# Causal attention inside a macaron block: a new order for the row maxima of the upper query tiles, and the place where their halves are combined

## The chip, the core and the metric

The kernel runs on one core of one Trainium2 chip. The metric is the device time of one execution in microseconds (us); less is better. The profile is of one execution, taken by the hardware profiler.

## What is computed

The block is x + 0.5·FFN(LN x), then x + Attention(LN x), then x + 0.5·FFN(LN x) again, on x of 4 x 1024 x 128 in fp32. The change lies in the attention: 16 heads of 64, 1024 tokens, four batches, causal mask.

```python
q = einsum('bsd,dhk->bshk', resid, W_Q)
k = einsum('bsd,dhk->bshk', resid, W_K)
v = einsum('bsd,dhk->bshk', resid, W_V)
scores = einsum('bqhc,bshc->bhqs', q, k) / sqrt(64)
scores = where(causal_mask, -1e6, scores)
probs = softmax(scores, axis=-1)
z = einsum('bhqs,bshc->bqhc', probs, v)
out = einsum('bqhc,chd->bqd', z, W_out) + b_out
```

The softmax needs the maximum of each query's scores over the keys that it may see.

## The kernel before

**The turn.** The function `attention` handles two heads at a time, one above the other on the partitions (64 each). One pair of heads of one batch is a turn; there are 4 batches x 8 pairs = 32 turns, written as a hardware loop over the batches (`Fori(0, B)`) whose body holds 8 turns. In turn u each engine works on the pair u (scores, exponentials, values) and already on the pair u+1 (projections and maxima). The order within the turn is written out by hand, once for each engine (TensorE from L1600, ScalarE from L1352, VectorE from L1204, GpSimd from L1043). Instructions of an engine run in that order, and semaphores tie the engines together.

**Scores.** `scores(u, s)` makes twelve steps S0 to S11 of a turn (`steps`, L907). Each has four groups of matmuls with the keys on the partitions, fp32 split into a high and a low part (L1495, L1497, L1499), the last of them (L1510) subtracting the row maxima, which lie in `QM`. Two mask matmuls (L1503) come in between where the step meets the diagonal. ScalarE then takes the exponential into one of six buffers `Pr` (L1293), GpSimd adds it into `pacc` (L1061; the first step of each half is a copy, L43), and TensorE multiplies it with the values into `zp` (L1523).

**Maxima.** `maximum(u, s, i)` on TensorE (L1460) makes, for one tile of 128 queries and one half of the keys, the scores with the queries on the partitions: a matmul for each head (L1477), w columns wide, and where the tile meets the diagonal, two mask matmuls for each head (L1482). `maximum(u, i)` on VectorE (L1078) reduces both heads at once (L1088), which takes 2w elements. There are twelve of them, M0 to M11, and the list `maxes` (L915) says which tile each is. The first eight (`NM1`) are the upper query tiles 4 to 7, each with two halves of the keys; their results go to `halves`, and one small instruction, the combine (L1095), takes the minimum of the two negated maxima of each tile into `NM[1]`. The last four are the lower query tiles, which have one half, and go straight to `NM[0]`. Later TensorE turns `NM` into rows (`max_rows`, L1457: for NM[0] behind M5 of the next turn, for NM[1] behind M11).

**Banks.** Scores, maxima, the projections of Q and K, and the output take turns on three double banks of PSUM, `sc[0]`, `sc[1]` and `wide`. The list `JOBS` (L929) gives the order of a turn, and each job uses the bank of the job three places ahead of it:

```python
JOBS = ("S2", "S3", "Q", "M0", "S4", "M1", "S5", "M2", "M3", "S6", "M4", "S7", "M5", "M6", "S8", "M7", "S9", "M8",
        "M9", "S10", "M10", "S11", "M11", "O", "S0", "S1", "K")
banks = (sc[0], sc[1], wide)
```

So `banks_free` (L1403) makes S5 wait until VectorE has reduced M0, S7 wait for the reduction of M3, S9 for M6, S11 for M9, M2 for the exponential of S4, M8 for that of S8, and so on. Between the jobs TensorE also does two steps of `values` at a time (after Q, M2, M5, V1, M11 and K), the sums (L1533), the row forms of the maxima and the projection of V (L1446 to L1448; V0 ahead of M6, V1 behind M8).

**VectorE in a turn** (L1208 to L1235): low parts of Q, M0, M1, first step of the inverse of the sums (L1103, which waits for ScalarE's `zinv`, L1283), M2, second step (L1106), M3, third step (L1110), M4 to M7, the combine, M8 to M11, the output added (L1117), the inverse steps of the other half, low parts of K.

**Widths.** In columns, with d for a tile on the diagonal, M0 to M7 are now 512, 128d, 512, 512, 256d, 512, 512d, 384d; M8 to M11 are 512d, 384d, 128d, 256d.

**Ahead of the loop** the same maxima are made once for the first pair (`u is None`), from L1569 on TensorE and L1178 on VectorE, with two banks in turn, between the layer norm of batches 2 and 3.

Of the kernel before, what the change touches and what calls it, by code (L numbers as in the profile page):

```python
# [843 lines left out]
def attention(nc, g, wq, wk, wv, wo, bo, S, routes):  # L844

    with ExitStack() as st:
# [54 lines left out]
        def begins(k, kt):  # L901
# [10 lines left out]

        tiles = [(t, half, min(CH, P * (t + 1) - CH * half)) for t in (*range(QT, ST), *range(QT))
                 for half in range(1 if t < QT else 2)]
        maxes = [tiles[i] for i in (0, 1, 2, 4, 3, 6, 7, 5, 11, 10, 8, 9)]  # L915
        NM1 = 2 * QT
        NMAX = len(maxes)

# [15 lines left out]
        def banks_of(x):  # L934
            return banks[JOBS.index(x) % 3]
# [4 lines left out]
        def uses(order, first, u, x):  # L940
            return first.index(x) + 1 if u is None else u * len(order) + (len(first) + order.index(x) + 1)
# [4 lines left out]
        def wide_count(u, x):  # L946
            return uses(WIDE, FIRST_WIDE, u, x)
# [120 lines left out]
        def _(dve):  # L1068
# [9 lines left out]
            def maximum(u, i):  # L1078

                t, half, w = maxes[i]  # L1080
                out = NM[0][:, t, 0:P:C] if t < QT else halves[:, half, t - QT, :]
                if u is None and i % 2:
                    dve.wait_ge(odd_ready, i // 2 + 1)
                    nc.vector.tensor_reduce(out, sc[1][:, :, 0:w], AX_X, ALU.max, negate=True).then_inc(odd_free, 1)  # L1084
                else:
                    dve.wait_ge(wide_ready, wide_count(u, i))
                    bank = wide if u is None else banks_of(f"M{i}")
                    nc.vector.tensor_reduce(out, bank[:, :, 0:w], AX_X, ALU.max, negate=True).then_inc(wide_free, 1)  # L1088
                if i == NM1 - 1:

                    if u is None:
                        dve.wait_ge(odd_free, NM1 // 2)
                    else:
                        dve.wait_ge(wide_free, wide_count(u, i))
                    nc.vector.tensor_tensor(NM[1][:, :, 0:P:C], halves[:, 0], halves[:, 1], ALU.min).then_inc(nm_ready, 1)  # L1095

            def inverse_sum(u, k, i, s):
# [78 lines left out]
            low(None, "Q1", 0)  # L1176
            low(None, "Q0", 0)
            maximum(None, 0)  # L1178
            maximum(None, 1)
            low_columns(2)  # L1180
            maximum(None, 2)
            maximum(None, 3)
            low_columns(3)
# [20 lines left out]
            with dve.Fori(0, B) as b:  # L1204
                for turn in range(NP):
                    j = turn % 2
                    u = b * NP + turn
# [457 lines left out]
def macaron(nc, x, W_Q, W_K, W_V, W_out, b_out, Wg, W1, b1, W2, b2, Ws1, bs1, Ws2, bs2, out):  # L1665
# [3 lines left out]
    with ExitStack() as st:  # L1669
        g = Ctx(nc, st)  # L1670
        g.n = "g"
        g.resid = g.sb("resid", [P, T, D])
        g.stats = g.sb("stats", [P, T, 6])
        g.xh, g.xl = g.sb("xh", [P, B * S], F32R), g.sb("xl", [P, B * S], F32R)
        g.ident, g.ident_b = g.sb("ident", [P, P]), g.sb("ident_b", [P, P], BF16)
        g.mask = g.sb("mask", [P, P], BF16)
        g.ident_s, g.mask_s = g.sb("ident_s", [P, P], BF16), g.sb("mask_s", [P, P], BF16)
        g.ones, g.eps = g.sb("ones", [P, W_Q.shape[2]]), g.sb("eps", [P, 1])
        NR = Routes.TILES(B * S, E)
        g.rank_i, g.rank = g.sb("rank_i", [P, E], mybir.dt.int32), g.sb("rank", [P, E])  # L1680
        g.number_i = g.sb("number_i", [P, NR], mybir.dt.int32)
        g.tile_no, g.tile_slots = g.sb("tile_no", [P, NR]), g.sb("tile_slots", [P, E])
        g.before = g.sb("before", [P, E, E])
        g.earlier, g.ones_b = g.sb("earlier", [P, P], BF16), g.sb("ones_b", [P, P], BF16)
        g.stage = 0
        g.swapped = g.sem("swapped")


        g.rows_loaded = [g.sem(f"rows_loaded{q}") for q in range(4)]
        g.wg_raw, g.wg_loaded = g.sb("wg_raw", [P, E]), g.sem("wg_loaded")  # L1690
        load_constants(nc, g, x, Wg)
        weights = ExpertWeights(nc, g, W1, b1, W2, b2, Ws1, bs1, Ws2, bs2)
        routes = Routes(nc, g, B * S, E, D)
        sparse_moe(nc, g, True, weights, routes, False)
        g.stage = 1
        attention(nc, g, W_Q, W_K, W_V, W_out, b_out, S, routes)
        g.stage = 2
        sparse_moe(nc, g, False, weights, routes, True, out)
# [22 lines left out]
```

## Time and profile before

| | us |
|---|---|
| median of 3 runs | 1885.53 (1883.22 to 1887.26) |
| profiled execution, its own time | 1887.61 |
| its span in the trace | 1885.6 |
| attention's 32 turns, roughly | 400 to 1536 of the span |
| busy over the span: TensorE, VectorE, ScalarE, GpSimd | 1615.4, 1065.0, 959.3, 1054.0 |

The time of the profiled execution is 2.0 above its span and 2.08 above the median. A busy time is the sum over an engine's instructions; an engine can be busy for a small share and still hold up the others, so the order of the instructions in one turn matters more here than the shares. A row of busy time by stretch has the stretch, its length, then for TensorE, its weight loads, VectorE, ScalarE and GpSimd the busy time and the number of instructions, then TensorE's granted clock as a share of full speed (2.4 GHz), the DMA engines' share and GB/s. Times in the rows are from the start of the span, and "idle before" is the engine's idle time ahead of an instruction, with what ended it.

### The profile page before, as it was taken

Reading aid. Unit: us, or ns where it says so; the run is one execution under the profiler, and the core shown is the slowest. Engines: PE = TensorE matmul, PEld = TensorE weight load, DVE = VectorE, ACT = ScalarE, POOL = GpSimd, SP = SyncE. Lnnn points to the kernel's source line nnn. Section 1 sums busy time; section 2 is a strip of 40 time slices with the busy share of each in tenths; the row PEclk is TensorE's granted clock in tenths of the full one; section 3 lists DMA queues with packets and bytes.
Section 4 is the critical chain, followed back from the end, with each engine's and each line's share of the span. In section 5 each row is a group of like instructions: output and inputs, shape, how many; then the busy total and the mean of one; then the engine's idle time right before and its main releaser. Section 6 shows DMA issues by size and latency. Waiting matters only on the chain. (4 is left out here: it accounts for less than half of the span.)

```text
span 1885.6 us, 33081 instructions
## 1 busy us (share of the span) xinstructions
PE 1615.4 (86%) x11568; PEld 1085.3 (58%) x11568; DVE 1065.0 (56%) x1584; ACT 959.3 (51%) x1539; POOL 1054.0 (56%) x797
## 2 busy tenths in 40 slices
PE   4656997389999999999999999999999976919992
PEld 4445775256566556556556656656656646717771
DVE  5543665665665665665655565555565564616663
ACT  4544775354544544544544544544544544717771
POOL 2572666055665665665655665666566531754663
PEclk9987999579999999999999999999999985959996
DMA  8484772540010010010001001001001001225755
GB/s 233 112 253 156 226 230 95 144 153 30 29 49 26 29 44 33 29 46 29 29 28 49 26 29 49 26 31 48 27 29 48 26 31 50 92 92 178 228 198 142
DMA packets 107949, 160.30 MB, mean 85 GB/s; under 512 B 20452, under 2 KB 83305, under 8 KB 100096
## 3 DMA queue, kind: packets, MB, share of 16 engines
q1 hardware_dynamic: 97792, 141.08, 23.3%
q0 software_dynamic: 9984, 16.96, 2.7%
q8 instruction: 103, 1.69, 0.4%
q14 instruction: 70, 0.57, 0.1%
HBM read 82.59 MB, written 44.38 MB: 67 GB/s over the span
## 5 line engine op out<-in xcount | busy, mean ns | idle before, releaser
L1061 POOL TENSOR_TENSOR pacc<-pacc,Pr 128x768 f32<-128x768 f32 (+3 forms) x320 | 549.0, 1716 | 213.4 <-ACT Pr L1293 198.2
L1293 ACT ACTIVATE Pr<-sc 128x1024 f32<-128x1024 f32 (+1 forms) x322 | 243.6, 767 | 236.8 <-PE sc L1510 236.8
L1523 PE MATMUL zp<-Pr,Vs 128*64 128x512 f32 (+3 forms) x1536 | 290.1, 499 | 0.0
L1088 DVE TENSOR_REDUCE halves<-sc 128x2 f32<-128x1024 f32 (+1 forms) x192 | 209.0, 1088 | 141.7 <-PE sc L1482 87.2
L442 POOL DMA_INDIRECT expert_rows<-yall,ring x184 | 185.2, 1007 | 174.9 <-DVE yall L600 131.6
L571 DVE TENSOR_TENSOR act_l<-act_f,act_h 128x512 fp32r<-128x512 f32 x248 | 171.6, 692 | 156.2 <-ACT act_f L693 156.2
L43 POOL TENSOR_TENSOR pacc<-Pr,ones_g 128x1024 f32<-128x1024 f32 x64 | 121.3, 1895 | 203.5 <-ACT Pr L1293 203.5
L436 POOL DMA_INDIRECT sorted_rows<-rows,slot_i x128 | 133.4, 1042 | 125.1 <-DVE expert_i L559 86.8
L1523 PEld LDWEIGHTS zp<-Pr,Vs 128*64 128x64 f32 x1536 | 93.2, 136 | 145.5 <-issue 120.6
L692 ACT ACTIVATE act_h<-bank,wslot 128x512 fp32r<-128x512 f32 x184 | 127.0, 690 | 61.5 <-PE bank L786 61.4
L1495 PE MATMUL sc<-QH,KH 64*128 64x512 f32 (+3 forms) x644 | 125.6, 386 | 14.2 <-issue 7.0
L693 ACT ACTIVATE act_f<-bank,wslot 128x512 f32<-128x512 f32 x184 | 127.5, 693 | 0.0
L1510 PE MATMUL sc<-QM,ones_r 64*128 64x512 f32 (+3 forms) x644 | 121.8, 375 | 0.0
L1117 DVE TENSOR_TENSOR resid_g<-wide,resid_g 128x1024 f32 (+1 forms) x33 | 40.4, 1225 | 140.8 <-PE wide L1547 140.8
L1497 PE MATMUL sc<-QH,KL 64*128 64x512 f32 (+3 forms) x644 | 109.0, 335 | 0.0
L1499 PE MATMUL sc<-QL,KH 64*128 64x512 f32 (+3 forms) x644 | 108.5, 333 | 0.0
L1477 PE MATMUL sc<-KH,QH 64*128 64x512 f32 (+3 forms) x524 | 107.2, 404 | 1.4 <-DVE NM L1084 0.8
L795 PE MATMUL bank<-act_h,wslot 128*128 128x512 f32 x248 | 104.3, 421 | 0.0
L1293 ACT ACTIVATE Pr<-wide 128x1024 f32<-128x1024 f32 x64 | 65.5, 1024 | 68.0 <-PE wide L1510 68.0
L796 PE MATMUL bank<-act_h,wslot 128*128 128x512 f32 x248 | 98.9, 399 | 0.0
L797 PE MATMUL bank<-act_l,wslot 128*128 128x512 f32 x248 | 98.8, 399 | 0.0
L1266 ACT ACTIVATE Vs<-one 128x512 f32<-128x512 f32 x68 | 40.6, 597 | 103.3 <-PE one L1448 103.2
(221 smaller groups left out, 3681.8 us busy)
## 6 DMA issues: line engine op xcount, KB each, us to landing
wslot<-split_weights SPq DMA_DIRECT2D x47, 1026.5 KB, 5.5
xbh<-xh_g SPq DMA_DIRECT2D x33, 512.0 KB, 3.0
xbl<-xl_g SPq DMA_DIRECT2D x33, 512.0 KB, 3.7
ring<-sorted_rows SPq DMA_DIRECT2D x46, 260.0 KB, 5.6
split_weights<-wslot SPq DMA_DIRECT2D x9, 1024.0 KB, 7.5
sorted_rows<-ring SPq DMA_DIRECT2D x4, 1495.0 KB, 12.4
sorted_rows<-empty SPq DMA_DIRECT2D x1, 5980.0 KB, 19.4
yall<-in_L_ffn_W SPq DMA_DIRECT2D x16, 256.0 KB, 6.7
```

The costliest lines, as they stand in the source:

```text
L43: return nc.gpsimd.tensor_tensor(out, in_, one.to_broadcast(shape), ALU.mult)
L436: nc.gpsimd.indirect_dma_start(X[:], bass.IndirectOffsetOnAxis(ap=slot_i[k][:, t:t + 1], axis=0), rows[:, t, :], None).then_inc(sent[2 * k ...
L442: nc.gpsimd.indirect_dma_start(R[:], bass.IndirectOffsetOnAxis(ap=to, axis=0), yrows[r % 4][:, j, :], None, bounds_check=routes.K * routes ...
L571: nc.vector.tensor_tensor(act_l[:, n % 2, f, :], act_f[:, f, :], f32(act_h[:, n % 2, f, :]), ALU.subtract).then_inc(low_ready, 1)
L692: nc.scalar.activation(act_h[:, s, f, :], hp[f][:], ACT.Silu, bias=b1)
L693: nc.scalar.activation(act_f[:, f, :], hp[f][:], ACT.Silu, bias=b1).then_inc(silu_ready, 1)
L1061: nc.gpsimd.tensor_tensor(old, old, new, ALU.add).then_inc(padd_ready, 1)
L1088: nc.vector.tensor_reduce(out, bank[:, :, 0:w], AX_X, ALU.max, negate=True).then_inc(wide_free, 1)
L1293: nc.scalar.activation(Pr[s % NPR][:, :, 0:w], banks_of(f"S{s}")[:, :, 0:w], ACT.Exp, scale=SCALE).then_inc(p_ready, 1)
L1495: mm(outs[a], KH[slot][h, kk], QH[slot][h, qq], start=True, stop=False)
L1510: last = mm(outs[a], ones_r[h, :], QM[slot][h, qq], start=False, stop=True)
L1523: last = mm(zp[h, q0 - CH * k:CH], Vs[turn // 2 % 2][:, kt, turn % 2 * P + a * C:turn % 2 * P + (a + 1) * C], Pr[s % NPR][:, a, 0:w], star ...
```

## The change

The order of the first eight maxima is altered, for the turns and for the stretch ahead of the loop alike. M0 to M7 become 384d, 512, 512, 256d, 512, 512, 128d, 512d. M8 to M11 stay. In the turns VectorE's combine moves from behind M7 to behind M8; it still waits for the reduction of M7 alone. Ahead of the loop it stays behind M7. Nothing is added or removed, and the order of everything else stays.

```diff
@@ -912,7 +912,7 @@
         tiles = [(t, half, min(CH, P * (t + 1) - CH * half)) for t in (*range(QT, ST), *range(QT))
                  for half in range(1 if t < QT else 2)]
-        maxes = [tiles[i] for i in (0, 1, 2, 4, 3, 6, 7, 5, 11, 10, 8, 9)]
+        maxes = [tiles[i] for i in (5, 0, 2, 3, 4, 6, 1, 7, 11, 10, 8, 9)]
         NM1 = 2 * QT
         NMAX = len(maxes)
@@ -1086,12 +1086,14 @@
                     dve.wait_ge(wide_ready, wide_count(u, i))
                     bank = wide if u is None else banks_of(f"M{i}")
                     nc.vector.tensor_reduce(out, bank[:, :, 0:w], AX_X, ALU.max, negate=True).then_inc(wide_free, 1)
-                if i == NM1 - 1:
+
+
+                if i == (NM1 if u is not None else NM1 - 1):
 
                     if u is None:
                         dve.wait_ge(odd_free, NM1 // 2)
                     else:
-                        dve.wait_ge(wide_free, wide_count(u, i))
+                        dve.wait_ge(wide_free, wide_count(u, NM1 - 1))
                     nc.vector.tensor_tensor(NM[1][:, :, 0:P:C], halves[:, 0], halves[:, 1], ALU.min).then_inc(nm_ready, 1)
```

## Rows read from the trace of the kernel before

**Rows 1.** Busy time by stretch: one turn, and one behind a batch's end
```profile
900.00:935.29 35.29, 34.33 (x290) 21.22 (x290) 20.62 (x24) 17.41 (x27) 22.23 (x15) 1.00 0.09 35
...
949.00:985.00 36.00, 32.01 (x246) 19.98 (x242) 19.84 (x31) 15.45 (x24) 19.06 (x13) 0.91 0.10 36
```

**Rows 2.** Waits of TensorE, 380 to 1526: total us, times, longest
```profile
PE wide L1495 <- DVE halves L1088: 12.6, 32, 0.4
...
PE sc L1495 <- DVE halves L1088: 6.6, 32, 0.2
PE wide L1418 <- DVEq L50: 5.6, 31, 0.3
PE wide L1477 <- ACT Pr L1293: 5.4, 32, 0.2
```

**Rows 3.** Timeline, TensorE, first part of a turn: M0, S4, M1, S5, M3, M4, S7
```profile
899.80 0.50 PE L1477 MATMUL sc<-KH,QH 64*128 64x512 f32 x2
...
900.14 0.40 PE L1495 MATMUL sc<-QH,KH 64*128 64x512 f32 x2
...
901.07 0.22 PE L1477 MATMUL wide<-KH,QH 64*128 64x128 f32 x2
...
901.63 0.45 PE L1495 MATMUL sc<-QH,KH 64*128 64x384 f32 x2 [0.20 <-DVE halves L1088]
...
904.38 0.50 PE L1477 MATMUL wide<-KH,QH 64*128 64x512 f32 x2
...
905.65 0.28 PE L1477 MATMUL sc<-KH,QH 64*128 64x256 f32 x2
...
906.46 0.50 PE L1495 MATMUL wide<-QH,KH 64*128 64x512 f32 x2 [0.40 <-DVE halves L1088]
```

**Rows 4.** Timeline, VectorE, same stretch: M0, two inverse steps, M3, M4
```profile
900.35 1.22 DVE L1088 TENSOR_REDUCE halves<-sc 128x2 f32<-128x1024 f32 x1 [1.20 <-PE sc L1477]
...
902.85 0.70 DVE L1103 SCALAR_TENSOR_TENSOR one<-one,zinv 128x512 f32<-128x512 f32 x1 [0.95 <-ACT zinv L1283]
...
904.59 0.69 DVE L1106 SCALAR_TENSOR_TENSOR one<-one,zinv 128x512 f32<-128x512 f32 x1
...
905.19 1.21 DVE L1088 TENSOR_REDUCE halves<-wide 128x2 f32<-128x1024 f32 x1
...
906.91 0.68 DVE L1088 TENSOR_REDUCE halves<-sc 128x2 f32<-128x512 f32 x1
```

**Rows 5.** Timeline, ScalarE: the exponentials of S4 and of S8
```profile
901.27 1.03 ACT L1293 ACTIVATE Pr<-sc 128x1024 f32<-128x1024 f32 x1 [0.76 <-PE sc L1510]
...
912.99 1.02 ACT L1293 ACTIVATE Pr<-wide 128x1024 f32<-128x1024 f32 x1 [1.13 <-PE wide L1510]
```

**Rows 6.** Timeline, TensorE, second part of the turn: M6, S8, M8
```profile
911.16 0.51 PE L1477 MATMUL sc<-KH,QH 64*128 64x512 f32 x2
...
911.60 0.48 PE L1495 MATMUL wide<-QH,KH 64*128 64x512 f32 x2
...
914.07 0.50 PE L1477 MATMUL wide<-KH,QH 64*128 64x512 f32 x2 [0.16 <-ACT Pr L1293]
```

**Rows 7.** Timeline, M9 (384d): its matmul, the step behind it, its reduction
```profile
917.39 0.44 PE L1477 MATMUL sc<-KH,QH 64*128 64x384 f32 x2
...
917.77 0.42 PE L1495 MATMUL sc<-QH,KH 64*128 64x384 f32 x2
...
918.00 0.96 DVE L1088 TENSOR_REDUCE NM<-sc 128x2 fp32r<-128x768 f32 x1 [0.78 <-PE sc L1482]
```

**Rows 8.** Timeline: GpSimd's copy and add, and the combine, in this turn
```profile
914.17 1.89 POOL L43 TENSOR_TENSOR pacc<-Pr,ones_g 128x1024 f32<-128x1024 f32 x1 [2.31 <-ACT Pr L1293]
914.29 1.80 DVE L1095 TENSOR_TENSOR NM<-halves 128x8 fp32r<-128x8 f32 x1
...
916.14 0.73 POOL L1061 TENSOR_TENSOR pacc<-pacc,Pr 128x256 f32<-128x256 f32 x1
```

**Rows 9.** Timeline, the combine ahead of the loop, with GpSimd idle
```profile
382.33 0.17 DVE L1095 TENSOR_TENSOR NM<-halves 128x8 fp32r<-128x8 f32 x1
```

## The prediction

> **What bounds the kernel now.** I looked first at busy time by stretch, because the change only touches the attention's turns. In a turn TensorE works 34.33 of 35.29 us at a granted clock of 1.00, and no other engine above 22.23 [rows 1]. So a turn is TensorE's work plus its stalls, and as the change removes no matmul, only stalls can go: about 1 us a turn, 32 times. The waits of TensorE say where they are: 32 times 0.39 us for the reduction of M3 (ahead of S7), 32 times 0.21 for that of M0 (ahead of S5), 0.18 for the output's addition (ahead of K), 0.17 for the exponential of S8 (ahead of M8) [rows 2]. These idle times understate: matmuls overlap by their fill time, so I take differences of start times on the timeline instead. Third, I replayed one turn by its timeline, with t counted from the first matmul of M0 at 899.80 [rows 3]. The reader is to see that S5 and S7 start 0.06 behind the end of a reduction (900.35 + 1.22 = 901.57, then 901.63; 905.19 + 1.21 = 906.40, then 906.46) [rows 3, 4].
>
> **Durations.** A reduction takes 1.21 to 1.22 us for 512 columns, 0.96 for 384, 0.68 for 256 [rows 4, 7]. On TensorE, start to start, M0 (512) takes 0.34 [rows 3], M6 (512d, behind other work than scores) 0.44 [rows 6], M9 (384d, likewise) 0.38 [rows 7]: 0.06 for 128 columns, so 256d is 0.33 and 128d 0.27 at such a place. An undivided 512 inside a run of scores is 0.23, from a score pass (0.93 of S4 from 900.14 to 901.07 in four passes [rows 3]).
>
> **Part one, M0 to S5.** M0 is 384d instead of 512. It takes TensorE 0.38, its reduction starts 0.61 after its first matmul and takes 0.96 [rows 7], so it ends at t = 1.57, and S5 may start at 1.63. TensorE itself is ready at 0.38 + 0.93 + 0.23 (S4, then M1 with 512) = 1.54. So S5 starts at 1.63, and it was 1.83: **0.20 gained**, 0.09 of stall left.
>
> **Part two, M3 to S7.** From S5 to M3 nothing changes: 904.38 - 901.63 = 2.75, so M3 starts at 4.38. M3 (256d, behind values) takes 0.33 and S6 0.93, so M4 starts at 5.64 and, being a plain 512 of 0.23, leaves TensorE ready for S7 at 5.87. The reduction of M3: VectorE reaches it behind the second inverse step, which ended at 905.28, t = 5.48; the chain of these steps hangs on ScalarE's work behind S4 (0.95 idle for zinv [rows 4]), which starts 0.04 later now, so 5.52. The reduction starts 0.09 ahead of such an end in the rows (905.19) [rows 4], so 5.43, and takes 0.68 instead of 1.21: 6.11, and S7 at 6.17. It was 906.46 - 899.80 = 6.66: **0.49 gained so far**. The stall was some 0.6 and is 0.30.
>
> Two new near misses in this part. M1's reduction grows from 128 to 512 columns: ready near 1.31 + 0.45, it ends near 2.97, and the first inverse step cannot start before 3.05 + 0.04 anyway, a margin of 0.12. M2 waits for the exponential of S4, which ends at 901.27 + 1.03, t = 2.50, plus 0.04 [rows 5]; M2 would start at 2.60. Both cost nothing, narrowly.
>
> **Part three, M6 to M8.** From S7 to M6 nothing changes (M5 stays 512): 911.16 - 906.46 = 4.70, so M6 starts at 10.87. M6 is 128d and costs 0.27 instead of 0.44, as its 384 columns come to lie elsewhere (the longer M1 and M4 above were paid out of stalls). S8 starts at 11.14, and it was 11.80: **0.66**. M8 waits for the exponential of S8 [rows 5] and keeps its distance from S8, 914.07 - 911.60 = 2.47 [rows 6]: 13.61 instead of 14.27. M7, now 512d, fits in (TensorE is ready near 13.3), and M6's short reduction has long released S9. The gain stays at 0.66.
>
> **Part four, the combine.** It takes 1.80 us now, starts 0.12 after GpSimd's copy and ends within 0.04 of the copy's end (914.17 + 1.89 = 916.06; 914.29 + 1.80 = 916.09), and its like took 0.17 ahead of the loop [rows 8, 9]. It waits for the copy. Today it delays M8's reduction from 914.3 to 916.0; nobody waits for that, since M10 is the next to use the bank. The cover is TensorE's projection of V and the values between M8 and M9, 3.3 us. After the change M8's reduction runs first, from t = 14.28 to 15.49. The copy, tied to S8's exponential, runs from 13.71 to 15.60, the small add (0.73) to 16.4. The combine ends between 15.7 and 16.5, and M9's reduction isn't ready before 918.00 - 0.66, t = 17.54. Gain and loss: 0, and what is late next if that cover goes is S11, which starts 0.06 behind the end of M9's reduction.
>
> The Trainium skill has this as a lock (SBUF — State Buffer, Who interferes with whom): a VectorE instruction with two SBUF inputs and a GpSimd instruction that reads SBUF exclude each other, the later one waiting for the whole of the first. By that rule, too, the combine would wait out one copy or add, and its new place costs nothing; the trace agrees for the old place, with 1.80 beside 0.17.
>
> **Ahead of the loop.** M7 becomes 512d there, with a reduction 0.25 longer and some 0.1 more on TensorE, and the row forms and statistics are queued behind it: 0.4 us lost, once. The columns ahead of it only change places.
>
> **Sum.** 32 x 0.66 = 21.1, less 0.4, gives 20.7 us. The profiled execution took 1887.61 (span 1885.6), so 1866.9 for its like; the median stands 2.08 lower, so 1864.8, forecast as **1865**. At a batch's end the clock falls (0.91 over 36 us [rows 1]) and TensorE's own work is longer there; that is the same before and after to within 1 or 2 us.
>
> **Rivals.**
> 1. *The margins are missed.* The long M1 (0.12) pushes the inverse steps, or M2 waits for S4's exponential. Each 0.1 late goes straight to S7. With 0.25 lost, 0.41 a turn remain: 13 us, 1873. For it: the margins are thin. Against: the chain in front starts from ScalarE and hardly moves.
> 2. *S7's stall goes altogether*, if the narrow reduction runs ahead of an inverse step's end by more than I allow: 0.30 more, 31 us, 1855. Against: VectorE's order is fixed and it shows no idle time between these steps in the rows.
> 3. *The stall only moves*: TensorE arrives earlier at K, at M8, at the sums, and waits there for engines tied to something else. Then 0 to 4 us, 1884. Against: the other engines' work behind M8 is released by TensorE in the same turn, and GpSimd has 13 us idle in one [rows 1].
> 4. *Slower: the combine is starved.* At its new place it comes upon GpSimd's copy, then its small add. If it were passed over until GpSimd falls idle for long, behind the two adds of S10 and S11, M9's reduction and with it S11 would come some 3 us late. It decides once the combine ends later than t = 17.54, and outweighs the gain once it ends later than 18.2. Say 3 us late: 32 x (3 - 0.66) = +75, 1960. Against: S10 comes behind M9 on TensorE, so GpSimd has nothing to run between the small add and S10's exponential, and anything that waits gets its turn near 16.4.
> 5. *Slower by the clock*: a busier TensorE is granted less. A grant of 0.98 would cost 0.02 x 34.33 = 0.69 a turn and eat the gain. At 0.97 it is 1.03, a net +12, 1897. Against: 34.33 busy of 35.29 came with 1.00, and the low value stands where it was less busy, 32.01 of 36 [rows 1].
>
> The Trainium skill (TensorE: Matmul & The Clock Gate, Part 1) says of the clock that activity releases the throttle; by that rule rival 5 costs nothing, and the trace agrees with 1.00 beside 0.91.
>
> **How the numbers follow.** Forecast as replayed, 1861 to 1869: 0.67. Rival 1: 0.14. Rival 2: 0.08. Rival 3: 0.07, of which 0.04 within 0.2% (3.8 us, about what a measurement can tell from no change) and 0.03 beyond. Rivals 4 and 5 together: 0.03, and 0.01 for something else that's slower. Faster: 0.67 + 0.14 + 0.08 + 0.03 = 0.92; same 0.04; slower 0.04. Range: from 0.85 a turn (27 us, part of rival 2) to rival 1's 13 us, 1858 to 1873; that the release lags of 0.06 may vary by 0.05 at two gates (3 us) is in it.
>
> **What would show it.** Right: turns of 34.6 us; TensorE's wait ahead of S5 near 0 and that ahead of S7 at about 0.1 instead of 0.39; M8 13.6 behind M0; a combine of 0.2 to 1.0 us; M9's reduction still waiting for TensorE. Wrong: an idle time of VectorE for zinv that has vanished (rival 1), a combine that ends later than M9's matmul (rival 4), a granted clock below 1.00 in mid-batch (rival 5), or larger waits ahead of K and M8 (rival 3).

## The result, and the profile after

The changed kernel takes 1865.23 us (median of 5, 1861.06 to 1867.5), and the kernel before, run again beside it, 1883.43 (median of 5, 1877.65 to 1887.26). The ratio is 0.9899, with a 95% interval of 0.9881 to 0.9916: 19 us faster, 16 to 22. The forecast was 1865, range 1858 to 1873, faster.

The profiled execution took 1861.06 with a span of 1858.1, 27.5 below the span of before. That is more than the change gives, and where the rest comes from is shown at the end of this section.

Busy time by stretch, one turn of the changed kernel (columns as in [rows 1]):

```profile
893.00:927.67 34.67, 34.31 (x291) 21.07 (x290) 19.08 (x25) 17.29 (x27) 22.21 (x15) 1.00 0.10 36
```

TensorE is as busy as before to 0.02 us (34.31 beside 34.33 [rows 1]) in a turn that is 0.6 us shorter. Only stalls have gone, and the granted clock stays at 1.00. The view of TensorE's waits, from 380 to 1526 as in [rows 2] (the columns are again total us, times, longest):

```profile
PE wide L1420 <- DVEq L50: 5.7, 32, 0.3
PE wide L1479 <- ACT Pr L1295: 5.5, 32, 0.2
```

Both entries for VectorE's reductions, 12.6 and 6.6 us before, are no longer listed. The waits ahead of K (L1420) and M8 (L1479) are what they were, 0.18 and 0.17 us a turn, so the stall hasn't moved there.

The timeline of a turn, TensorE, from M0 at 890.94 (times from there are again called t). The lines are M0, S4 with its second pass, M1, S5, M2, M3, M4, S7, M6, S8, M8; from L1097 on, line numbers are two higher than before:

```profile
890.94 0.44 PE L1479 MATMUL sc<-KH,QH 64*128 64x384 f32 x2
...
891.32 0.48 PE L1497 MATMUL sc<-QH,KH 64*128 64x512 f32 x2
891.63 0.39 PE L1499 MATMUL sc<-QH,KL 64*128 64x512 f32 x2
...
892.33 0.40 PE L1479 MATMUL wide<-KH,QH 64*128 64x512 f32 x2
892.56 0.44 PE L1497 MATMUL sc<-QH,KH 64*128 64x384 f32 x2
...
893.61 0.49 PE L1479 MATMUL sc<-KH,QH 64*128 64x512 f32 x2
...
895.48 0.39 PE L1479 MATMUL wide<-KH,QH 64*128 64x256 f32 x2
...
896.82 0.39 PE L1479 MATMUL sc<-KH,QH 64*128 64x512 f32 x2
...
897.18 0.50 PE L1497 MATMUL wide<-QH,KH 64*128 64x512 f32 x2
...
901.88 0.33 PE L1479 MATMUL sc<-KH,QH 64*128 64x128 f32 x2
...
902.14 0.48 PE L1497 MATMUL wide<-QH,KH 64*128 64x512 f32 x2
...
904.61 0.50 PE L1479 MATMUL wide<-KH,QH 64*128 64x512 f32 x2 [0.17 <-ACT Pr L1295]
```

The same turn on VectorE and ScalarE: the reduction of M0, the exponential of S4, zinv, the first inverse step, M2, the second inverse step, M3:

```profile
891.55 0.96 DVE L1088 TENSOR_REDUCE halves<-sc 128x2 f32<-128x768 f32 x1 [1.26 <-PE sc L1484]
...
892.53 1.03 ACT L1295 ACTIVATE Pr<-sc 128x1024 f32<-128x1024 f32 x1 [0.88 <-PE sc L1512]
...
893.46 0.62 ACT L1285 ACTIVATE zinv<-zinv 128x512 f32<-128x512 f32 x1
...
894.11 0.70 DVE L1105 SCALAR_TENSOR_TENSOR one<-one,zinv 128x512 f32<-128x512 f32 x1
894.72 1.22 DVE L1088 TENSOR_REDUCE halves<-sc 128x2 f32<-128x1024 f32 x1
...
895.85 0.69 DVE L1108 SCALAR_TENSOR_TENSOR one<-one,zinv 128x512 f32<-128x512 f32 x1
...
896.45 0.68 DVE L1088 TENSOR_REDUCE halves<-wide 128x2 f32<-128x512 f32 x1
```

Two releases are to be seen. 892.53 + 1.03 = 893.56, and M2 starts 0.05 later at 893.61: M2 waits for S4's exponential, which the view of waits doesn't list as a wait of the matmul. 896.45 + 0.68 = 897.13, and S7 starts 0.05 later at 897.18: S7 still waits for M3's reduction. Both ends lie on one chain: S4's end, its exponential, zinv, first inverse step, M2, second inverse step, M3, S7.

The combine and its neighbours in this turn, as [rows 8]:

```profile
904.72 1.89 POOL L43 TENSOR_TENSOR pacc<-Pr,ones_g 128x1024 f32<-128x1024 f32 x1 [1.67 <-ACT Pr L1295]
...
905.28 1.23 DVE L1088 TENSOR_REDUCE NM<-wide 128x2 fp32r<-128x1024 f32 x1 [0.16 <-PE wide L1484]
...
906.43 0.22 DVE L1097 TENSOR_TENSOR NM<-halves 128x8 fp32r<-128x8 f32 x1
906.69 0.72 POOL L1061 TENSOR_TENSOR pacc<-pacc,Pr 128x256 f32<-128x256 f32 x1
...
908.55 0.96 DVE L1088 TENSOR_REDUCE NM<-sc 128x2 fp32r<-128x768 f32 x1 [1.91 <-PE sc L1484]
```

The copy ends at 906.61, the combine at 906.65, and GpSimd's small add starts at 906.69, 0.08 behind the copy as before. The combine takes 0.22 instead of 1.80 us, and 1.91 us of idle time stand ahead of M9's reduction where it was 0.78 [rows 7].

**What the two profiled executions also differ in.** From the combine near 454 to the last one, 30 turns, it is 1069.85 us before (454.47 to 1524.32) and 1046.76 after (454.05 to 1500.81), 23.1 less. The usual turn went from 35.27 to 34.68, which is 17.7 of it. The other 5.4 lie at the three ends of a batch, where the hardware loop starts over: those turns took 36.54, 41.07 and 39.70 us before and 36.17, 36.15 and 37.79 after. Ten microseconds from TensorE's restart behind the second end, before and then after:

```profile
968.03:978.03 10.00, 9.79 (x56) 6.24 (x56) 2.69 (x4) 3.79 (x6) 4.94 (x4) 0.70 0.05 13
```

```profile
956.34:966.34 10.00, 10.00 (x76) 5.75 (x76) 6.38 (x14) 5.36 (x8) 6.72 (x5) 1.00 0.07 19
```

The granted clock is 0.70 in one (in part at the lower level of 1.2 GHz) and 1.00 in the other. TensorE had just stopped for 3.01 us before and for 1.37 us after, and the view of waits names nothing that it waited for there ("issue"). A second profile of the changed kernel (a1 below) has 38.94, 37.57 and 39.30 at these places, so this varies from execution to execution and isn't shown to be an effect of the change. Over the 39 batch ends in the 13 profiles of this case, the length of the stop goes with it. Behind the 15 stops of at most 1.69 us the clock stayed at 1.00; of the 24 stops of 2.56 to 3.02 us, 17 came with a fall and 7 did not. Without a fall the turn is 1.2 to 3.1 us longer than usual, which is the stop plus 0.1 (plus 0.4 at one end of e8); with one it is 4.0 to 5.8. It may be why single runs of one kernel lie up to 11 us apart (1876.71 to 1887.56 for the kernel before over its 23 runs beside e1, e2, e3 and e5), and it makes the usual turn the better measure in what follows.

### The profile page after: what moved, and what is told of

Same layout as the page of the kernel before. It is cut to its first block and busy times, and to the rows that moved or that the text cites. A ratio compares the mean times of both kernels' runs of the same rounds, so it can differ in the third digit from the quotient of the medians.

```text
span 1858.1 us, 33081 instructions
## 1 busy us (share of the span) xinstructions
PE 1607.0 (86%) x11568; PEld 1075.7 (58%) x11568; DVE 1017.3 (55%) x1584; ACT 956.1 (51%) x1539; POOL 1053.5 (57%) x797
## 5 line engine op out<-in xcount | busy, mean ns | idle before, releaser
L1088 DVE TENSOR_REDUCE halves<-sc 128x2 f32<-128x768 f32 (+2 forms) x192 | 199.8, 1044 | 149.2 <-PE sc L1484 149.2
L1497 PE MATMUL sc<-QH,KH 64*128 64x512 f32 (+3 forms) x644 | 129.5, 398 | 6.3 <-issue 5.7
L1479 PE MATMUL sc<-KH,QH 64*128 64x512 f32 (+3 forms) x524 | 108.2, 409 | 1.5 <-DVE NM L1084 0.8
L1088 DVE TENSOR_REDUCE NM<-sc 128x2 fp32r<-128x768 f32 x64 | 52.9, 826 | 86.1 <-PE sc L1484 86.1
```

The lines of the kernel that those rows point to most:

```text
L1497: mm(outs[a], KH[slot][h, kk], QH[slot][h, qq], start=True, stop=False)
```

## The experiments

Theory A says that S7 is set by the chain above, which starts with ScalarE's work on S4. Theory B is the recorded prediction read as a plain sum: 0.20 from S5, 0.29 more from S7, 0.17 from M6. The combine's place is worth nothing in both. In each kernel below only the list of tile indices, the combine's place or a filler differs; an edit that is shown is against the changed kernel. Ratios are to the kernel before, with 95% intervals. "Turn" is the median distance between two combines. What decides in most of them is when S7 starts, so here is what lies ahead of it, in one turn of each profile (t in us):

| | S5 | M3's reduction ends | M4 | S7 | turn |
|---|---|---|---|---|---|
| before | 1.83 | 6.60 | 5.85 | 6.66 | 35.27 |
| changed | 1.62 | 6.19 | 5.88 | 6.24 | 34.68 |
| e3 | 1.82 | 6.07 | 5.93 | 6.16 | 34.72 |
| e5 | 1.62 | 6.71 | 5.80 | 6.77 | 35.40 |
| e6 | 1.73 | 6.19 | 5.89 | 6.25 | 34.70 |
| e4 | 1.63 | 5.92 | 5.83 | 6.06 | 34.49 |
| e9 | 1.82 | 5.79 | 5.85 | 6.08 | 34.54 |

In the first two, e5 and e6, S7 starts 0.05 to 0.06 behind the reduction of M3. In e3, e4 and e9 it starts 0.23 behind M4, which is what an M4 of 512 columns takes TensorE: there the reduction had ended early enough, and TensorE's own work sets S7.

**e1, the order alone.** The list of the changed kernel, the combine left behind M7.

```diff
-                if i == (NM1 if u is not None else NM1 - 1):
+                if i == NM1 - 1:
```

> The new order of the maxima alone, with the combine left behind M7. Theory: the combine's place is worth nothing, so the turn is 34.67 us as in the changed kernel and the time is the same to 2 us (near 1865). The combine waits again for GpSimd's copy (1.5 to 1.6 us, ending with it), M8's reduction ends near t = 16.9, and M9's reduction still finds its matmul unfinished. Rival (the combine's delay of M8 was a cost of its own): the turn is longer than 34.67 by 0.1 us or more, 3 us or more over the run.

1865.37 us, ratio 0.9906 (0.9885 to 0.9928), turn 34.70. The combine waits again: it takes 1.48 us and ends with the copy:

```profile
909.54 1.89 POOL L43 TENSOR_TENSOR pacc<-Pr,ones_g 128x1024 f32<-128x1024 f32 x1 [1.66 <-ACT Pr L1293]
...
909.98 1.48 DVE L1095 TENSOR_TENSOR NM<-halves 128x8 fp32r<-128x8 f32 x1
```

909.54 + 1.89 = 911.43; 909.98 + 1.48 = 911.46. All of the gain is there without the move.

**e2, the move alone.** The old list, the combine behind M8.

> The old order with the combine behind M8. Theory: turn of 35.27 us as in the kernel before, time equal to it within 0.1%. The combine itself falls from 1.80 us to what is left of GpSimd's copy: M8's reduction would end at t = 15.70 and the copy at 16.26, so 0.5 to 0.6 us, unless the small add of 0.73 is let through first (then 1.3 to 1.4). Rival: 0.05 us a turn or more gained, since M8's bank comes free 1.7 us earlier.

1884.59 us, ratio 1.0006 (0.9994 to 1.0019), turn 35.27 as before. So it is worth nothing, as expected. The combine takes 0.21, not 0.5 to 0.6: M8's reduction ended at t = 16.15, later than I wrote (15.70), and the copy at 16.25. It was not held up by the small add.

**e3, only the narrow M3.** The old list with M3 and M4 exchanged.

```diff
-        maxes = [tiles[i] for i in (5, 0, 2, 3, 4, 6, 1, 7, 11, 10, 8, 9)]
+        maxes = [tiles[i] for i in (0, 1, 2, 3, 4, 6, 7, 5, 11, 10, 8, 9)]
```

> Of the new order only the narrow M3: widths 512, 128d, 512, 256d, 512, 512d, ... with the combine behind M8. Theory A (the chain zinv, inverse step, M2, inverse step, M3 on VectorE sets S7): the reduction of M3 is 0.53 shorter and its chain isn't touched, so S7 starts at t = 6.13 to 6.18 instead of 6.66, 0.48 to 0.53 us a turn or 16 us, M8 at 13.76. Theory B (the parts of the recorded prediction add up: S5 0.20, S7 0.29, M6 0.17): only 0.29 a turn, 9 us.

1866.51 us, ratio 0.9919 (0.9899 to 0.9939), turn 34.72: 0.55 of the 0.59 us. S7 starts at t = 6.16 (theory A: 6.13 to 6.18), though S5 is still held by M0's reduction (t = 1.82). Theory B's 0.29 is about half of what came. The last 0.04 are no longer theory A's chain, though. M3's reduction, M4 and S7:

```profile
896.67 0.68 DVE L1088 TENSOR_REDUCE halves<-wide 128x2 f32<-128x512 f32 x1
```

```profile
897.21 0.39 PE L1479 MATMUL sc<-KH,QH 64*128 64x512 f32 x2
897.44 0.46 PE L1497 MATMUL wide<-QH,KH 64*128 64x512 f32 x2
```

The reduction ends at 897.35, so the chain would let S7 start near 897.40, and TensorE is ready at 897.21 + 0.23 = 897.44. With the stall ahead of S5 left in, the two paths are almost level.

**e5, only the shorter M0.** List (5, 1, 2, 4, 3, 6, 7, 0, 11, 10, 8, 9).

> Of the new order only the shorter M0: widths 384d, 128d, 512, 512, 256d, 512, 512d, 512. S5's wait for M0's reduction goes (S5 at t = 1.62 instead of 1.83). Theory A (S7 is set by ScalarE's and VectorE's chain, which begins behind S4's exponential; a diagonal M0 puts S4's end 0.07 to 0.11 later): M2 waits for S4's exponential, S7 is 0.07 later than before, and the run is 0 to 3 us slower, though the largest visible stall but one is gone. Theory B (stalls of TensorE add up): 0.20 a turn gained, 6 us.

1888.58 us, ratio 1.0029 (1.0015 to 1.0044), turn 35.40: slower by 0.13 a turn. The wait ahead of S5 is gone (S5 at t = 1.62), and S7 comes 0.12 later all the same, behind a longer wait. The view of waits, 380 to 1526:

```profile
PE wide L1497 <- DVE halves L1088: 18.2, 32, 0.6
```

18.2 beside 12.6 us before [rows 2]. Theory B is refuted. S4's exponential starts at t = 1.59 in e5 and 1.47 before [rows 5], since a diagonal M0 puts S4 0.03 later and makes its first pass 0.07 longer; with that chain S7 moves by 0.11, from 6.66 to 6.77.

**a1, the changed kernel again,** beside e4, e6 and e7.

> The changed kernel once more, beside the next three on the same chip. Both theories: near 1865 us, 0.990 of the kernel before, turn 34.67 us.

1866.38 us, ratio 0.9895 (0.9876 to 0.9915), turn 34.69.

**e4, M3 and M6 of the changed kernel exchanged.** List (5, 0, 2, 1, 4, 6, 3, 7, 11, 10, 8, 9): M3 is 128d, M6 256d.

> Widths 384d, 512, 512, 128d, 512, 512, 256d, 512d: M3 and M6 of the changed kernel exchanged. Theory A: the reduction of M3 takes 0.41 instead of 0.68 and releases S7 at t = 5.97; TensorE itself is ready near 6.06, so S7 starts there instead of 6.24, without the 0.1 of a restart, and M6 costs 0.07 more. 0.15 to 0.25 us a turn better than the changed kernel, 5 to 8 us, near 1859. Rival: S7 isn't released by that reduction but TensorE-bound, and the wider M6 costs 0.07 a turn, 2 us slower than the changed kernel.

1856.62 us, ratio 0.9843 (0.9824 to 0.9862), 10 us below a1. The turn is 34.49, so 0.20 of it is explained, 6 us over the 32 turns; the rest is within what the batch ends vary by (37.38, 35.71 and 35.75 here). TensorE (M3, M4, S7) and the reduction of M3:

```profile
893.44 0.33 PE L1479 MATMUL wide<-KH,QH 64*128 64x128 f32 x2
...
894.72 0.40 PE L1479 MATMUL sc<-KH,QH 64*128 64x512 f32 x2
894.95 0.42 PE L1497 MATMUL wide<-QH,KH 64*128 64x512 f32 x2
```

```profile
894.40 0.41 DVE L1088 TENSOR_REDUCE halves<-wide 128x2 f32<-128x256 f32 x1
```

The reduction ends at 894.81; S7 starts at 894.95, t = 6.06, directly behind M4's 0.23. It is TensorE's own work that sets it now.

**e6, M1 and M7 of the changed kernel exchanged.** List (5, 7, 2, 3, 4, 6, 1, 0, 11, 10, 8, 9): 0.11 us more for TensorE ahead of S5.

> Widths 384d, 512d, 512, 256d, 512, 512, 128d, 512: M1 and M7 of the changed kernel exchanged, so that TensorE has 0.11 us more ahead of S5 and 0.11 less behind S8. Theory A: M2 no longer waits for S4's exponential (TensorE comes later), S7 stays at t = 6.24 to 6.29 since VectorE's chain sets it, and the mask's columns are free both there and behind S8: same time as the changed kernel to 2 us. Rival (TensorE's own work sets S7): S7 0.11 later, 3.5 us slower.

1865.37 us, ratio 0.9899 (0.988 to 0.9919), turn 34.70: no difference. M2 no longer waits (t = 2.69, beside an exponential that ends at 2.62), and S7 stands at 6.25 all the same. 0.11 us of TensorE's work went in ahead of S7 for nothing, since the chain sets its time. Less work behind S8 brought nothing either: M8 waits for S8's exponential, 0.36 instead of 0.17.

**e7 and e8, a filler behind the combine.** One and two reductions whose results nobody uses; the maxima are those of the changed kernel.

```diff
                     nc.vector.tensor_tensor(NM[1][:, :, 0:P:C], halves[:, 0], halves[:, 1], ALU.min).then_inc(nm_ready, 1)
+                    if u is not None:
+                        for z in range(2):
+                            nc.vector.tensor_reduce(spare_max[:, z:z + 1], spare[:], AX_X, ALU.max)
```

> The changed kernel with one more reduction of 1024 fp32 from SBUF (near 1.2 us) on VectorE behind the combine in each turn; its result isn't used. VectorE is idle for 1.91 us there. Theory: nothing, 34.67 a turn. Rival (work between M8 and M9 already costs): up to 1.2 a turn, 38 us.

> The changed kernel with two such reductions behind the combine, about 2.4 us of VectorE in a gap of 1.91. M9's reduction starts about 0.5 late. Theory (S11 is released 0.06 behind M9's reduction): S11 and the rest of the turn 0.45 to 0.55 late, a turn of 35.15 to 35.25 us, 15 to 18 us in all, so the cover of the combine's new place ends where the recorded prediction put it. Rival (nobody waits for M9's reduction, or other slack takes it): 34.68 a turn.

With one, 1862.75 us, ratio 0.9876 (0.9854 to 0.9897), turn 34.69: nothing lost. With two, 1867.2 us, ratio 0.9898 (0.9876 to 0.992), turn 34.80: 0.12 lost, and not 0.5. VectorE (fillers, M9) and TensorE (M9, S11) of e8:

```profile
912.31 2.33 DVE L1101 TENSOR_REDUCE spare_max<-spare 128x1 f32<-128x1024 f32 x2
...
914.57 0.94 DVE L1089 TENSOR_REDUCE NM<-sc 128x2 fp32r<-128x768 f32 x1
```

```profile
913.70 0.44 PE L1484 MATMUL sc<-KH,QH 64*128 64x384 f32 x2
...
915.56 0.38 PE L1502 MATMUL sc<-QH,KH 64*128 64x256 f32 x2 [0.18 <-DVE NM L1089]
```

The release is as expected: M9's reduction ends at 915.51, S11 starts at 915.56, 1.86 behind M9, where it was 1.62 in the changed kernel. But the fillers were 2.33 long and overlap their neighbours by 0.1 each, so the reduction was 0.27 late, not 0.5; and of S11's 0.24 only half reaches the turn, because TensorE had a little slack behind it: from M11 to the row form behind it (L1459) it was 0.44 in the changed kernel (910.35 to 910.79) and 0.34 in e8 (916.32 to 916.66). The direction of the theory holds, and my size for it was four times too large.

**e9, M0 without the diagonal,** on top of e4. List (0, 5, 2, 1, 4, 6, 3, 7, 11, 10, 8, 9); **e10** is e4 again beside it.

> Widths 512, 384d, 512, 128d, 512, 512, 256d, 512d: M0 and M1 of the 128-at-M3 kernel exchanged. Theory: M0's reduction ends at t = 1.77 and holds S5 to 1.82 (1.63 there), so M2 is at 2.85 and M3 near 4.62 instead of 4.55; ScalarE's chain runs 0.12 earlier, but S7 is TensorE-bound in this order, so it starts near 6.13 instead of 6.06: 0.07 a turn worse than the 128-at-M3 kernel, 2 us, and still 0.12 better than the changed kernel. Rival (the mask in M0 is what costs, as it delays S4's exponential): 0.1 a turn better, 3 us.

> The 128-at-M3 kernel once more, beside the last one on the same chip. Near 0.984 of the kernel before, turn 34.49 us.

e9: 1857.26 us, ratio 0.9848 (0.9829 to 0.9867), turn 34.54. e10: 1854.26 us, ratio 0.9831 (0.9813 to 0.9849), turn 34.49. S5 is back at t = 1.82 in e9, yet S7 is at 6.08, only 0.02 behind e4. The rival is out, and the theory's 0.07 a turn was 0.05. Of the kernels tried, e4's order is the fastest.

## Why the prediction was right

The direction, the main gate (S7 behind M3's reduction) and the gain of each part to 0.1 us held. That the time came out within 1 us of the forecast is in part luck, as two errors of 2 us cancelled (see the sum).

**What bounds the kernel: right.** TensorE's work in a turn is unchanged to 0.02 us and only its stalls went.

**Part one, S5 at 1.63: the time right (1.62), the meaning wrong.** The 0.20 is not a gain by itself. e5 has it alone and is slower, e3 leaves it out and has 0.55 of 0.59. It only lets TensorE come earlier to a point that another chain sets; part two's own working had S7 set by that chain. No more than 0.05 a turn was seen to hang on S5 (e9 beside e10, where TensorE itself sets S7). Nor is 0.09 of stall left ahead of S5: S4 took 1.01 instead of 0.93 (891.32 to 892.33), so TensorE was ready at 892.33 + 0.23, t = 1.62, just when the reduction of M0 released it. That both fell on the forecast time is luck.

**Part two, S7 at 6.17: measured 6.24,** the term that was mis-sized. The replay added 0.04 for S4's later start. S4's first pass behind mask matmuls also takes 0.31 (891.32 to 891.63) instead of 0.24 (900.14 to 900.38 in the kernel before, line below), so the exponential started 0.12 later and with it zinv, both inverse steps and M3's reduction. For the same reason M2, a near miss in the prediction, did wait: it started at 2.67 instead of 2.60, and M3 at 4.54 instead of 4.38. That cost nothing, as M3's reduction was behind the inverse step anyway. But TensorE came to M4 at 5.88 where the replay had 5.64: 0.07 for M2's wait, 0.10 because M2 behind a wait took 0.43 to the values (893.61 to 894.04) instead of 0.33, and 0.08 because S6 stands behind M3's masks. So the stall ahead of S7 is 6.24 - (5.88 + 0.23) = 0.13, and not 0.30: less was left to gain there than rival 2 was priced at. Rival 1 came true by 0.07 us of the 0.25 it was priced at.

```profile
900.38 0.39 PE L1497 MATMUL sc<-QH,KL 64*128 64x512 f32 x2
```

**Part three: right.** M6 took 0.26 (0.27), S8 to M8 stayed 2.47, M8 stood at 13.67 (13.61). A gain of 0.60 from M0 to M8, for 0.66.

**Part four, the combine worth nothing: right,** by e1 and e2. It ended with the copy. Of rival 4 nothing is seen, and e7 and e8 show that the room was at least the 1.2 us of one filler, with a first loss at 2.33. One reading was wrong: the combine did not delay M8's reduction from 914.3. That reduction starts 0.66 behind M8's matmul when nothing holds it (t = 14.92 and 14.26 in e2), so it was delayed from near 914.7. Nothing in the sum hung on it.

**Ahead of the loop: right.** Between the low part of the first K and that of the next K (L1076) it is 39.46 us before (356.56 to 396.02) and 39.83 after (355.56 to 395.39), 39.84 in a1: 0.37 lost, for 0.4.

**The sum.** 32 x 0.60 - 0.4 = 18.8 us, beside 19 (16 to 22) measured; the recorded 20.7 is in that interval too. The recorded sum started from a median of 1885.53 that further runs put at 1883.43, which took back what the terms were too large by. The statement that the batch ends are the same to within 1 or 2 us didn't hold for single executions: the two profiled ones differ by 5.4 there.

**Rivals 2, 3 and 5** didn't occur: S7's stall is still there (0.13), the waits ahead of K and M8 are equal, the clock in mid-batch is 1.00.

## What to carry to other kernels

When a hand-written order has several engines waiting on each other, list for each stall the end that releases it, and follow that end back: a visible stall that lies ahead of a point set by another chain can be removed without any gain (e5), and one reduction cut from 1.21 to 0.68 us in the right place can be worth nearly all of it (e3). Put the short tile where its consumer is next in the queue, and give the long one to a place whose bank isn't needed soon. When a replay by rows decides on margins of 0.1 us, take a matmul's duration from a row with the same neighbour in front, and compare the length of the repeated turn rather than single times of the whole program.

## What the runs showed of the hardware

- A VectorE minimum of 128x8 took 1.80, 1.48 and 0.22 us and ended each time within 0.04 us of the end of GpSimd's copy, and 0.17 with GpSimd idle. The wait is inside the instruction's own row. The Trainium skill's rule (SBUF — State Buffer, Who interferes with whom), that a VectorE instruction with two SBUF inputs waits for the whole of the one on GpSimd, agrees with all four. GpSimd's next add started 0.08 us behind its copy with and without a waiting minimum.
- A waiting consumer started 0.05 to 0.06 us behind the end of the instruction that releases it, on both pairs of engines read here (VectorE to TensorE, ScalarE to TensorE).
- The first fp32 pass of S4 (512 columns) behind bf16 mask matmuls took 0.31 us start to start, and 0.24 behind a plain maximum.
- At a batch's end a turn cost between 1.2 and 5.8 us more than a usual one, over 39 ends. TensorE stopped for 1.1 to 3.0 us there. The granted clock fell to the 1.2 GHz level behind 17 of the 24 stops of 2.56 us and more, and behind none of the 15 stops of 1.69 us and less. What sets the length of the stop, and which of the long ones bring a fall, was not tried.
